# A graph layer with a residual layer norm: instruction order on four engines, and GpSimd rounds half of each of 23 units

## What was changed

The lists of all engines are put in another order, on a grid of four steps per half unit in place of one, with new tables. A side job is cut finer: the sum of a degree, its square root, the refinement, and the high and low part of `y` each have their own step; a spill moves one row block at a time. Loads of `raw`, `nat` and `xs` follow new tables, and unit 0 comes in two transfers and not four. TensorE waits for the high part of `y` first and for the low part only at the third product, and turns finished rows after a unit and not before its last quarter; 35 warm-up products replace 30. At the end one layer norm chain covers both halves of the last row block, and ScalarE normalises the first half, VectorE the second.

For units 2 to 24 (the third to the twenty-fifth) GpSimd rounds the second half (128 x 1024) by `tensor_copy`, signalled by a semaphore of its own; ScalarE leaves that half out.

```diff
+SUB = 4
+PARTS = [(n, h) for n in range(W0) for h in range(4 if n < 2 else 2)]
+STEPS = SUB * len(PARTS)
+POOLED = range(2, 25)
...
+        def pooled(n, i):
+            return sum(m < n or m == n and i >= TB // 2 for m in POOLED)
+        def hi_done(eng, n, i):
+            if n in POOLED and i >= TB // 2:
+                eng.wait_ge(hi_pooled, pooled(n, i))
+            else:
+                eng.wait_ge(hi_ready, split_done(n, i) - pooled(n, i))
...
         @block.gpsimd
...
+            def round_half(n):
+                pool.wait_ge(halves_used, 2 * (n - SPLIT_SLOTS) + 2)
+                if n in DIAG:
+                    pool.wait_ge(diag_ready, DIAG_DONE[n])
+                else:
+                    pool.wait_ge(raw_loaded[n % RAW_SLOTS], raw_count(n))
+                nc.gpsimd.tensor_copy(split_at(hi, n, HALF, HALF), raw_at(n, HALF, HALF)).then_inc(hi_pooled, 1)
+            for n in range(UNITS):
+                if n in DIAG:
+                    add_identity(n)
+                if n in POOLED:
+                    round_half(n)
...
         @block.scalar
...
+                if now % SUB == SUB - 1:
+                    n, h = PARTS[now // SUB]
+                    if not (h and n in POOLED):
+                        round_part(n, h)
...
         @block.vector
             def take_part(n, h):
                 size = UNIT // parts(n)
-                dve.wait_ge(hi_ready, split_done(n, h * 4 // parts(n)))
+                hi_done(dve, n, h * 4 // parts(n))
...
+            for t in range(*HALVES[1]):
+                residual(last, t, t + 1)
+                statistics(last, t, t + 1)
+                aggregate(last, t, t + 1)
+            variance(last)
+            take_shift(last)
+            normalise_last()
...
         @block.tensor
             def multiply(n, e=None):
                 for i in order(n):
-                    if i == TB - 1 and e is not None:
-                        turn(e)
...
-                    if n == FIRST_USE[jt]:
-                        pe.wait_ge(y_ready, jt + 1)
+                    first = n == FIRST_USE[jt]
+                    if first:
+                        pe.wait_ge(yhi_ready, jt + 1)
...
+                        if first and c == 0:
+                            pe.wait_ge(y_ready, jt + 1)
...
+                if e is not None:
+                    turn(e)
```

More of the change, by code:

```diff
@@ L54 @@
 SUMMED_BLOCKS = (6, 7)
-DEGREES_AT = OPENS[7]
+DEGREES_AT = OPENS[-1]
 SUMS = (4, 6)
@@ L130, in columns @@
     return out
[L133 to L158, removed]
+SUB = 4
+PARTS = [(n, h) for n in range(W0) for h in range(4 if n < 2 else 2)]
+STEPS = SUB * len(PARTS)
+POOLED = range(2, 25)
+TRANSFERS = [(0, 0), (0, 1), (1, 0), (1, 1)] + [(n, None) for n in range(2, UNITS)]
@@ L162 @@
+LOAD_AFTER = [0, 1, 1, 4, 5, 7, 7, 8, 9, 10, 10, 13, 13, 13, 13, 15, 15, 18, 18, 19, 20, 20, 21, 21, 21, 24, 24, 26,
+              26, 26, 27, 29, 30, 30, 30, 31, 34, 34, 35, 36, 37, 38, 39, 40, 40, 40, 41, 43, 45, 45, 45, 46, 47, 47,
+              48]
+XS_AFTER = [6, 10, 14, 16, 21, 22, 24, 31, 32, 37, 42, 49, 49, 49, 49]
 GROUPS = [(0, 1), (1, 2), (2, 3), (3, 4), (4, 5), (5, 6), (6, 7), (7, 8), (8, 9), (9, 11), (11, 13), (13, 14),
           (14, 16), (16, 18), (18, 20), (20, 22), (22, 24), (24, 28), (28, 32)]
-MAKE_AT = [4, 8, 12, 15, 18, 22, 23, 32, 38, 47, 50, 54, 67, 72, 75, 90, 91]
@@ L166 @@
[L166 to L177, removed]
-COLUMN_UNITS = [n for n in range(W0) if pass_of(n) in SUMS and n != OPENS[SUMS[0]]]
[L179 to L186, removed]
@@ L191 @@
-XS_AFTER = [3, 8, 10, 12, 12, 17, 25, 26, 35, 35, 36, 39, 42, 42, 45]
+BY_ACT = [m for m in range(len(NATS)) if m not in BY_VECTOR]
+SUM_AT = [0, 1, 1, 10, 19, 19, 36, 50, 60, 60, 70, 83, 88, 91, 101, 102, 109, 109, 126, 129, 141, 150, 150, 162, 174,
+          174, 174, 177, 197, 204, 204, 212, 214, 224, 241, 250, 250, 251, 269, 280, 287, 288, 296, 306, 310, 323,
+          328, 329, 329, 337, 357, 364, 364, 371, 377, 385, 386, 395]
+ROOT_AT = [3, 19, 50, 64, 86, 92, 108, 114, 131, 166, 177, 209, 229, 251, 301, 323, 339, 382, 395]
@@ new lines @@
+HIGH_AT = [6, 22, 54, 66, 87, 94, 117, 117, 133, 172, 180, 212, 240, 257, 305, 325, 343, 398, 399]
+COPY_AT = [35, 35, 38, 40, 69, 77, 82, 82]
+BY_DVE = sorted([*BY_VECTOR, *HALVED])
+COLUMN_UNITS = [n for n in range(W0) if pass_of(n) in SUMS and n != OPENS[SUMS[0]]]
+SUM_V_AT = [0, 0, 11, 16, 17, 43, 45, 57, 60]
+DEGREE_AT = [0, 19, 49, 60, 77, 87, 106, 114, 130, 159, 178, 211, 225, 248, 287, 317, 337, 374, 393]
+FACTOR_AT = [0, 19, 49, 60, 79, 94, 113, 122, 130, 161, 179, 211, 231, 251, 303, 322, 338, 389, 395]
@@ new lines, with at_step @@
+LOW_AT = [6, 22, 54, 62, 82, 95, 118, 127, 132, 166, 181, 223, 241, 255, 306, 326, 341, 398, 399]
+SPILL_AT = [29, 33, 42, 42, 64, 72, 72, 74, 96, 98, 105, 105, 137, 137, 145, 145, 193, 194, 200, 200, 268, 268, 274,
+            274, 355, 355, 362, 362]
+COLUMNS_AT = [155, 164, 176, 176, 185, 204, 277, 289, 297, 307, 310, 314, 327, 331, 333, 347, 353]
+DEGREES_STEP = 367
+W_STEP = SUB * PARTS.index((W0 - 2, 0))
+def at_step(table, step):
+    return [i for i, at in enumerate(table) if at == step]
@@ L252, in build @@
         raw_loaded = [sem(f"raw_loaded{s}") for s in range(RAW_SLOTS)]
-        first_raw = [sem(f"first_raw{i}") for i in range(4)]
+        first_raw = [sem(f"first_raw{i}") for i in range(2)]
         second_raw = sem("second_raw")
@@ L263, in build @@
         hi_ready = sem("hi_ready")
+        hi_pooled = sem("hi_pooled")
         lo_ready = sem("lo_ready")
@@ L377, in _, with load_raw @@
         def _(sp):
-            def load_raw(n):
+            def load_raw(n, part=None):
                 if n >= RAW_SLOTS:
@@ L390, in load_raw @@
                     src = at[half * B + jt // T][:, jt % T * R:(jt % T + 1) * R]
[L391 to L396, removed]
+                    if part is not None:
+                        loaded = first_raw[part] if n == 0 else raw_loaded[s] if part else second_raw
+                        sp.dma_start(raw_at(n, part * HALF, HALF),
+                                     src[:, part * HALF:(part + 1) * HALF]).then_inc(loaded, 16)
                     else:
@@ L430, in _ @@
             load_xs(0)
[L431 to L440, removed]
+            for j, (n, part) in enumerate(TRANSFERS):
+                load_raw(n, part)
+                for i in at_step(XS_AFTER, j):
+                    load_xs(1 + i)
+                for i in at_step(LOAD_AFTER, j):
+                    load_nat(FIRST + i)
                 if n == 42:
@@ L450, in _ @@
                 q = e % ROWBLOCKS * TB
-                for h, (a, b) in enumerate([(0, TB)] if e < NB - 1 else HALVES):
-                    if e < NB - 1:
-                        sp.wait_ge(normed, TB * (e + 1))
+                for a, b in [(0, TB)] if e < NB - 1 else HALVES[::-1]:
+                    if a == 0:
+                        sp.wait_ge(normed, TB * e + b)
                     else:
-                        sp.wait_ge(normed_v, b)
+                        sp.wait_ge(normed_v, TB // 2)
                     sp.dma_start(out[e // ROWBLOCKS][:, q + a:q + b, :],
@@ L471, in _, with add_identity @@
             pool.wait_ge(ident_ready, 1)
-            for n, places in DIAG.items():
+            def add_identity(n):
                 pool.wait_ge(raw_loaded[n % RAW_SLOTS], raw_count(n))
-                for i in places:
+                for i in DIAG[n]:
                     u = subtiles(n)[i][1] % TB
@@ L487, in round_part @@
                 if n == 0:
-                    act.wait_ge(first_raw[h], 16)
+                    act.wait_ge(first_raw[h // 2], 16)
                 elif n == 1 and h < 2:
@@ L527, in hi_of_y, with root_of_degrees, copy_out @@
                                          scale=dinv[:, t:t + 1]).then_inc(yhi_ready, 1)
-            def make(i):
+            def root_of_degrees(i):
                 a, b = GROUPS[i]
                 take_root(i, deg[:, :], 0, b - a)
-                hi_of_y(i)
-            def copy_out(i):
+            def copy_out(i, s):
                 half, _ = PASSES[i]
@@ L539, in copy_out @@
                     act.wait_ge(nat_summed_v, by_vector(LAST_THERE))
[L540 to L543, removed]
+                closes_done(act, i, s, 0)
+                nc.scalar.activation(zacc[:, half * ROWBLOCKS + s, 0, :], z[s][0][:, :],
+                                     ACT.Copy).then_inc(spilled_a, 1)
             def hi_of_w():
@@ L563, in scale_x, with normalise @@
                 last.then_inc(x_scaled, 1)
-            def normalise(e):
+            def normalise(e, a=0, b=TB):
                 act.wait_ge(shift_ready, e + 1)
-                for t in range(TB):
+                for t in range(a, b):
                     nc.scalar.activation(xslot(e)[:, t, :], xslot(e)[:, t, :], ACT.Identity,
@@ L570, in normalise, with root_of_var @@
                                          scale=rstd[:, e % 2, t:t + 1]).then_inc(normed, 1)
```

(187 more changed lines are left out.)

## What the kernel has to compute

```python
deg  = jnp.sum(adj_matrix, axis=1)                    # 4096 x 4096, float32
dinv = (deg + 1.0) ** (-0.5)
aug  = dinv[:, None] * (adj_matrix + jnp.eye(n)) * dinv[None, :]
h    = jax.nn.relu(aug @ x @ weight)                  # x: 4096 x 256, weight: 256 x 256
y    = x + h
return (y - mean(y)) / jnp.sqrt(var(y) + 1e-05)       # over the last axis
```

## Baseline

| | before |
|---|---|
| time, median of 3 runs (lowest, highest) | 415.44 us (414.66, 416.92) |
| the profiled execution: its time, its span | 417.32 us, 414.4 us |
| granted TensorE clock, mean | 0.991 of full speed |
| TensorE busy | 389.8 us (94%) |
| VectorE busy | 296.4 us (72%) |
| ScalarE busy | 288.1 us (70%) |
| GpSimd busy | 23.4 us (6%) |
| DMA | 137.95 MB, mean 333 GB/s |

### Profiler output for the unedited kernel

How to read it: one execution, slowest core, us unless ns; L and a number is a source line. 1 busy time by engine, 2 the same in 40 slices (tenths; PEclk the granted TensorE clock), 3 DMA queues, 4 the chain that set the end, 5 groups by cost and what they waited for, 6 DMA issues and landing times.

```text
span 414.4 us, 5198 instructions
## 1 busy us (share of the span) xinstructions
PE 389.8 (94%) x1820; PEld 322.2 (78%) x1820; DVE 296.4 (72%) x525; ACT 288.1 (70%) x403; POOL 23.4 (6%) x38
## 2 busy tenths in 40 slices
PE   8679997999999999999999989999999999999992
PEld 7557785778888888877888878887887887888792
DVE  3678665767967974568995788457678778777766
ACT  4577678877789977677968778767557457546711
POOL 0001000000000110100010110000000004020000
PEclk9899999999999999999999999999999999999998
DMA  8999999999999999999999998998983435367102
GB/s 284 420 419 423 418 419 418 421 419 421 418 421 421 418 421 418 421 420 413 403 409 407 416 411 329 415 402 307 328 331 105 168 135 179 127 183 266 59 0 102
DMA packets 30376, 137.95 MB, mean 333 GB/s; under 512 B 2576, under 2 KB 2576, under 8 KB 18704
## 3 DMA queue, kind: packets, MB, share of 16 engines
q1 hardware_dynamic: 30352, 137.64, 83.8%
HBM read 133.43 MB, written 4.19 MB: 332 GB/s over the span
## 4 chain that ended last, share of the span: by engine, by line
PE 29%; DMA 29%; DVE 17%; ACT 16%; issue 4%; SPq 3%; POOL 1%; DVEq 0%; ACTq 0%
DMA raw<-in_at 20%; DVE lo L646 8%; PE z L943 8%; PE z L945 7%; PE z L944 7%; ACT hi L495 7%; DMA xs<-in_x 5%; DMA early<-in_nat 4%; ACT natx L514 3%; ACT natx L568 2%; PE z L991 2%; DVE y_soon L760 2%; PE z L993 2%; PE z L992 2%; ACT early L514 1%
## 5 line engine op out<-in xcount | busy, mean ns | idle before, releaser
L646 DVE TENSOR_TENSOR lo<-raw,hi 128x1024 fp32r<-128x1024 f32 (+1 forms) x132 | 155.2, 1197 | 60.7 <-ACT hi L495 60.2
L495 ACT ACTIVATE hi<-raw 128x1024 fp32r<-128x1024 f32 (+1 forms) x132 | 132.3, 1025 | 59.4 <-PE z L945 40.9
L943 PE MATMUL z<-hi,y_soon 128*128 128x512 f32 x256 | 101.3, 396 | 11.8 <-DVE y_soon L702 5.6
L945 PE MATMUL z<-hi,y_soon 128*128 128x512 f32 x256 | 100.4, 392 | 0.0
L944 PE MATMUL z<-lo,y_soon 128*128 128x512 f32 x256 | 100.2, 391 | 0.0
L943 PE MATMUL z<-hi,y_late 128*128 128x512 f32 x248 | 97.3, 392 | 1.9 <-DVE lo L646 1.9
L944 PE MATMUL z<-lo,y_late 128*128 128x512 f32 x248 | 96.6, 390 | 0.0
L945 PE MATMUL z<-hi,y_late 128*128 128x512 f32 x248 | 96.5, 389 | 0.0
L514 ACT ACTIVATE natx<-natx 128x2048 f32<-128x2048 f32 (+3 forms) x44 | 64.5, 1468 | 7.7 <-DMA natx<-in_nat 7.5
L943 PEld LDWEIGHTS z<-hi,y_soon 128*128 128x128 f32 x256 | 48.4, 189 | 25.6 <-DVE lo L646 14.0
L943 PEld LDWEIGHTS z<-hi,y_late 128*128 128x128 f32 x248 | 46.6, 188 | 13.1 <-DVE lo L646 3.7
(11 more groups left out here) (66 smaller groups left out, 281.0 us busy)
## 6 DMA issues: line engine op xcount, KB each, us to landing
raw<-in_at SPq DMA_DIRECT2D x62, 1024.0 KB, 11.7
natx<-in_nat SPq DMA_DIRECT2D x29, 1024.0 KB, 12.9
early<-in_nat SPq DMA_DIRECT2D x20, 1024.0 KB, 17.3
xs<-in_x SPq DMA_DIRECT2D x16, 256.0 KB, 11.5
natx<-in_x SPq DMA_DIRECT2D x8, 512.0 KB, 9.4
out<-natx SPq DMA_DIRECT2D x7, 512.0 KB, 5.6
natx<-in_nat SPq DMA_DIRECT2D x4, 768.0 KB, 8.4
natx<-in_nat SPq DMA_DIRECT2D x4, 512.0 KB, 4.7
```

The lines of the kernel that those rows point to most:

```text
L495: nc.scalar.activation(split_at(hi, n, h * size, size), raw_at(n, h * size, size), ACT.Copy).then_inc(hi_ready, 1)
L646: nc.vector.tensor_tensor(split_at(lo, n, h * size, size), raw_at(n, h * size, size), split_at(hi_f, n, h * size, size), ALU.subtract).the ...
L943: nc.tensor.matmul(z[s][c][:, :], y_hi, hi[:, a:a + RB], start=opens, stop=False)
L945: done = nc.tensor.matmul(z[s][c][:, :], y_lo, hi[:, a:a + RB], start=False, stop=closes)
```

## Expected

TensorE was taken to bound the kernel, with gains only where it waits for operands: 415.4 - 3 (finished rows) - 3 (cut chains, ScalarE's relief) - 1.5 (end) + 1.5 (GpSimd's stalls) = 409.4 us, range 402 to 419.

## Timing with the edit

Faster: a run takes 2.7% less time than it did.

| | before | after |
|---|---|---|
| time, median (lowest, highest) | 416.18 us (414.66, 417.02) | 404.64 us (404.53, 404.88) |
| ratio, 95% interval | | 0.9727 (0.9694 to 0.9761): faster by 11.5 us |
| the profiled execution: its span | 414.4 us | 402.8 us |
| TensorE, VectorE, ScalarE, GpSimd busy, us | 389.8, 296.4, 288.1, 23.4 | 388.2, 300.2, 267.9, 57.9 |

A forecast was written before the change was run, and what follows sets the result against it.

The forecast's parts named there:

- the bet that GpSimd's copies would not hold VectorE up enough to lose: Units 2 to 24: copies blocking VectorE would not make the kernel slower; slower overall was given 0.22.
- 3 of the 13.9 us that remain: TensorE's weight loads waiting for low parts: cut factor chains and 23 roundings taken off ScalarE win 3 of 13.9 us.
- Finished rows, 3 of 4.4 us: TensorE's waits for low parts of finished rows: turning them after the unit wins 3 of 4.4 us.
- The end, 1.5 us: Last 9.4 us, holding 5.5 us of VectorE's work: one joint chain in place of two saves 1.5 us.
- GpSimd's stalls, 1.5 us: Loss set against the gains: stalls caused by GpSimd cost 1.5 us.
- the copy of 2 to 3 us: GpSimd's copy of a half: expected 2 to 3 us, bounded at 5.7 us by scaling its addition.
- a lock by which each copy also blocks VectorE: Port pair shared by VectorE and GpSimd: 2 us copies make VectorE 5.9 against 5.5 per unit, about 419 us; one in five.
- a copied half may come 8.2 us after its buffer frees: Slack for GpSimd's copy: 8.2 us, one and a half units; copy plus VectorE's subtraction, 3 + 1.2 us, fits.

## Looking back

### Why the prediction was right, and where its sum was not

The forecast was faster, 409.4 us in a range of 402 to 419; 404.6 us was measured, against 416.2 before. The direction and the place of the gain (TensorE's waits for its operands) were right, and so was the bet that GpSimd's copies would not hold VectorE up enough to lose. The win was twice as large as the 6 us forecast, and the copies were priced wrongly: the sum charged them with 1.5 us of stalls and let ScalarE's relief share in a gain of 3 us, but on top of the reordering they brought 8.1 us. That 404.6 lay in the range is owed to the range's low end, not to the sum.

**The main cause.** The two halves of the change are worth much more together than apart. With the reordering alone, ScalarE rounding every half, the kernel took 412.7 us, 3.1 less than before; with GpSimd's copies alone in the old order, 416.0 us, no change; with both, 404.6 us. The copies count in units 6 to 24 (a unit is 128 x 2048 values, 24 matmuls): these took 108.2 us before, 113.8 with the reordering alone and 103.7 with both. From unit 29 on the reordering alone wins as much as the whole change, 6.0 us. The new lists keep the long waits of the middle away, such as the 3.2 us at unit 8, where ScalarE's old list stood still for an x tile; with the loads put back in the old order under the new lists the kernel as a whole took 432.1 us, but unit 8 still ran without a wait. GpSimd's copies let the second half of a unit come without standing in line behind ScalarE's sums and roots, as it did in the reordering alone, where two late halves and the waits they caused cost 5.0 us at units 10 and 11, a stretch at the lower clock included. Of the 8.1 us that the copies add to the reordering, about 5.9 are the line and 2.1 ScalarE's time: with the copies kept and 24.0 us of useless roundings put into ScalarE's list in place of those taken out, the kernel still took 406.8 us. This holds for these tables, which place the sums as if the second half weren't in ScalarE's list; an order made for ScalarE alone wasn't tried.

**The step that was mis-sized: "3 of the 13.9 us that remain".** TensorE's weight loads waited 17.7 us for low parts before. The prediction set aside the longest of these waits, 3.8 us, which is the one ahead of the first product, and gave the cut chains and ScalarE's relief together 3 us of the other 13.9. Of those 13.9 us only 3.6 are left, so about 10 went; some of that was lost again at units 4 and 5, where TensorE waited 3.3 us for a `y` and then ran at the lower clock. At the starts of the units, units 6 to 12 win 4.6 us and units 29 to 47 another 3.1. Either part undone alone costs about 8 us: without the copies the kernel took 412.7 us, with the factor chains whole again, at the late step, 412.8. The 3.1 us of units 29 to 47 go with the chains (108.7 us with them whole, 105.2 in the whole change, 105.3 without the copies, 108.3 before). The prediction counted the 23 roundings as time; the runs show that their place counted for nearly three times as much.

**Finished rows, 3 of 4.4 us.** The prediction expected this from turning a finished row after the unit. The amount came (3.0 us from the start of unit 48 to that of unit 62); the reason is not shown. With the turn put back inside the unit the kernel took 406.45 us, 1.8 more, but its runs spread from 404.76 to 407.05, and in the one traced, the fastest, the span was as long (402.9 against 402.8 us) and TensorE waited for no row. What that trace gains must come from elsewhere: the high part of a finished row is now made ahead of a half unit, and the low part of the last row is ready 3.6 us after the addition begins and not 4.4. So the match of this term is in part luck.

**The end, 1.5 us.** It came to nothing: from the start of unit 62 to the end of the span it took 25.9 us before and 25.8 after. VectorE's busy time in the last 9.4 us fell from 5.50 to 4.29 us, but one chain of dependent steps still follows the last product: from the last matmul of the unit products to the end, 9.7 us became 9.3, and the rest was spent ahead of it.

**GpSimd's stalls, 1.5 us, and the copy of 2 to 3 us.** The copy took 1.04 us undisturbed and 1.46 on average, shorter than estimated. The prediction gave one chance in five to a lock by which each copy also blocks VectorE, for 2 us and with the kernel at 419 us. The blocking is there, but small, and it reaches TensorE mainly near the start. At 129.62 us a copy took 4.52 us. The timelines of GpSimd (first line) and VectorE in the whole change:

```profile
129.62 4.52 POOL L487 CAST hi<-raw 128x1024 fp32r<-128x1024 f32 x1 [2.11 <-DMA raw<-in_at]
```

```profile
128.96 0.87 DVE L707 SCALAR_TENSOR_TENSOR y_soon<-xs,dinv,y_soon 128x256 fp32r<-128x256 f32 x2
129.75 1.22 DVE L648 TENSOR_TENSOR lo<-raw,hi 128x1024 fp32r<-128x1024 f32 x1
130.88 1.22 DVE L665 TENSOR_TENSOR colsum<-colsum,raw 128x1024 f32<-128x1024 f32 x1
132.02 1.22 DVE L648 TENSOR_TENSOR lo<-raw,hi 128x1024 fp32r<-128x1024 f32 x1
```

VectorE's instructions with two inputs in SBUF follow each other until 133.2 us; the copy ends 1 us later. In the other direction a 128 x 1 product with two such inputs, 0.16 us long elsewhere, took 0.88 us beside a copy that had begun just before it, and it stood on the chain to TensorE's 3.3 us wait:

```profile
43.74 1.05 POOL L487 CAST hi<-raw 128x1024 fp32r<-128x1024 f32 x1 [4.76 <-DMA raw<-in_at]
```

```profile
43.92 0.88 DVE L688 SCALAR_TENSOR_TENSOR dinv<-tmp,inv 128x1 f32<-128x1 f32 x1
```

The Trainium skill, SBUF — State Buffer, "Who interferes with whom", says that a VectorE instruction with two SBUF inputs contends with a GpSimd instruction that reads SBUF, and that whichever issues second blocks. The product at 43.92 agrees; so does the copy at 129.62, which began beside a running VectorE instruction, except that it went on waiting for three more that began after it. The prediction had worked out that a copied half may come 8.2 us after its buffer frees; that covers even 4.5 + 1.2 us. VectorE was busy 6.7 us longer with the copies than with the reordering alone (300.2 against 293.5), about 0.3 us a copy and not the feared 2. The 1.5 us set for stalls were somewhat low: without the copies unit 6 began at 50.1 us, with them at 52.7. Of these 2.6 us, 1.0 is the later start of unit 5, most of it the 0.7 us by which the product was held up, and 1.6 are unit 5 itself, which ran at the lower clock.

**What stays open.** What the new load order is worth by itself, and whether cutting the chains or only placing them early feeds `y` in time: both runs on this moved more than the one thing. Also what the place of the turn is worth, between nothing and about 2 us, and how near an order made for ScalarE alone would come without the copies.

### What to carry to other kernels

An engine that works through a fixed list can be late by what stands ahead in the list more than by how busy it is: look at what it waited for just before the late instruction. Work whose input is ready early can gain from an engine with nothing else in its list, even a slower one (here 1.46 us a copy against 1.02 us a rounding), once the other lists are ordered for it; in the old order the same move gained nothing. Two parts of a change can be worth little apart and much together, so undo each by itself before either is credited.

### What the hardware showed beyond that

A pause of TensorE can cost more than its length. In the whole change it waited 3.28 us at 42.2 us for a `y`; some 1.5 us after it went on, the granted clock fell to the lower of its two levels, 1.2 GHz, for about 3.4 us. Three stretches of its windows (TensorE alone, with the clock):

```profile
42.00:45.50 3.50, 0.22 (x2) 1.00 1.02 424
45.50:48.00 2.50, 2.50 (x9) 0.80 1.00 413
48.00:50.00 2.00, 2.00 (x7) 0.50 1.01 422
```

Unit 5 took 7.24 us where an undisturbed one takes 5.44: 1.8 us more for the same 24 matmuls. The length of the pause alone doesn't decide. In the reordering alone the clock stayed at 1.00 through pauses of up to 1.1 us at units 2 to 4, and unit 5 took 5.60 us; but after a pause of 1.84 us that ended at 76.58 us it was 0.50 from 77.7 to 81.1 us. The kernel before paused 2.9 us up to 70.4 us, and its clock stayed at 1.00 to 80 us. At its start, after a pause of some 3.6 us between the warm-up and the first product, its clock was 0.75 from 13.5 to 16 us and 0.51 from 16 to 18.2, and unit 0 took 8.46 us. In the whole change the warm-up has five more products and ends at 11.75 us, just ahead of the first product at 12.04; the clock stayed at 1.00 there and unit 0 took 7.63 us. No run varied the warm-up alone.
